# Page-major or partition-major: the row order of the sorted arrays between routing and leaves

## What was changed

Row p of page n of a tree lay at row n*128 + p of the sorted array; it now lies at row p*48 + n. A pair of neighbouring pages is then, for each partition p, one piece of two rows, 2 KB, in DRAM, where it was two pieces of 1 KB that lay 128 KB apart. The loads of pairs and the stores of pairs use the new view. The slot that routing computes, n*128 + p as a whole number, is split into p (bitwise and with 127) and n (shift by 7), and p*48 + n is written as the index for the scatters and gathers. The cast to integers goes to a scratch tile, and three VectorE operations on 128 x 12 elements follow it in each of the 8 chunks.

```diff
+        slot_i = cut(3 * TC * NTREE, 1)[:, 0, :].bitcast(I32).rearrange("p (i t r) -> p i t r", i=3, r=NTREE)
...
                 sp.dma_start(z_d[:, 2 * j:2 * j + 2, :],
-                             sorted_z[r][n * 2 * P:(n + 1) * 2 * P, :].rearrange("(s p) d -> p s d", p=P)
+                             sorted_z[r].rearrange("(p s) d -> p s d", p=P)[:, 2 * n:2 * n + 2, :]
                              ).then_inc(zs_ready[j], 16)
...
-                act.dma_start(sorted_o[r][n * 2 * P:(n + 1) * 2 * P, :].rearrange("(s p) d -> p s d", p=P),
+                act.dma_start(sorted_o[r].rearrange("(p s) d -> p s d", p=P)[:, 2 * n:2 * n + 2, :],
                               o_d[:, 2 * j:2 * j + 2, :]).then_inc(o_stored[j], 16)
...
-                wait_count(dve, slotf_ready, b)
+                wait_count(dve, slotf_ready, 3 * b)
...
-                wait_count(dve, slotf_ready, b + 1)
-                dve.tensor_copy(sloti[:, bass.ds(b * TC, TC), :], slotf).then_inc(slot_ready, 1)
+                wait_count(dve, slotf_ready, 3 * b + 1)
+                dve.tensor_copy(slot_i[:, 0], slotf).then_inc(slotf_ready, 1)
+                wait_count(dve, slotf_ready, 3 * b + 2)
+                dve.tensor_scalar(slot_i[:, 1], slot_i[:, 0], P - 1, None, ALU.bitwise_and)
+                dve.tensor_scalar(slot_i[:, 2], slot_i[:, 0], 7, None, ALU.logical_shift_right).then_inc(slotf_ready, 1)
+                wait_count(dve, slotf_ready, 3 * b + 3)
+                dve.scalar_tensor_tensor(out=sloti[:, bass.ds(b * TC, TC), :], in0=slot_i[:, 1], scalar=float(ST), in1=slot_i[:, 2],
+                                         op0=ALU.mult, op1=ALU.add).then_inc(slot_ready, 1)
```

## What the kernel has to compute

```python
cur = jnp.zeros((N,), jnp.int32)
for _ in range(DEPTH):                                   # 4 levels
    score = jnp.einsum('nd,nd->n', xf, node_w[cur]) + node_b[cur]
    cur = 2 * cur + 1 + (score >= 0).astype(jnp.int32)
sel = jax.nn.one_hot(cur - N_NODES, N_LEAVES, dtype=xf.dtype)
hidden = jax.nn.relu(jnp.einsum('nd,ldh->lnh', xf, w1) + b1[:, None, :]) * sel.T[:, :, None]
out = jnp.einsum('lnh,lho->no', hidden, w2) + sel @ b2
...
attn = jax.nn.softmax(jnp.einsum('bqd,bkd->bqk', q, k) * scale, axis=-1)
return jnp.einsum('bqk,bkd->bqd', attn, v)
```

## Where the time went without the edit

| | |
|---|---|
| time, median of 3 runs | 721.99 us (720.33 to 723.22) |
| profiled execution, its own time | 724.9 us |
| span of the profile | 723.2 us |
| PE busy | 613.5 us (85%) |
| VectorE (DVE) busy | 456.2 us (63%) |
| GpSimd (POOL) busy | 387.3 us (54%) |
| ScalarE (ACT) busy | 265.6 us (37%) |
| DMA moved | 116.85 MB in 68,899 packets |

### Its profile

One profiled execution on the slowest core, in us unless ns is written; L12 is line 12 of the kernel. 1 busy time (PEld: TensorE's weight loads), 2 busy tenths in 40 slices (PEclk: granted clock), 3 DMA queues, 4 the chain that ended last, 5 costly groups with the idle time before them and its releaser, 6 DMA issues. The chain is left out here.

```text
span 723.2 us, 12494 instructions
## 1 busy us (share of the span) xinstructions
PE 613.5 (85%) x3378; PEld 406.8 (56%) x3378; DVE 456.2 (63%) x1328; ACT 265.6 (37%) x683; POOL 387.3 (54%) x478
## 2 busy tenths in 40 slices
PE   2699999999999999975999986524787688887897
PEld 1356666666666666652456665412454455555776
DVE  3566766666666665537566786423576677774677
ACT  1222222222222222211545544012465356665554
POOL 5668864444444444431002656677777474673771
PEclk9699999999999999997999996557999799998999
DMA  4111179930000000001100134149999999998896
GB/s 142 44 45 45 44 294 423 371 153 0 0 0 0 0 0 1 1 0 39 79 0 1 58 142 171 51 151 367 363 342 346 319 348 343 301 357 276 282 340 221
DMA packets 68899, 116.85 MB, mean 162 GB/s; under 512 B 7923, under 2 KB 58867, under 8 KB 66038
## 3 DMA queue, kind: packets, MB, share of 16 engines
q1 hardware_dynamic: 38518, 68.08, 25.8%
q0 software_dynamic: 10752, 29.37, 12.2%
q10 hardware_dynamic: 19584, 18.88, 7.6%
HBM read 53.39 MB, written 54.53 MB: 149 GB/s over the span
## 5 line engine op out<-in xcount | busy, mean ns | idle before, releaser
L1028 PE MATMUL ps<-weights,tab 128*128 128x256 f32 (+1 forms) x384 | 124.1, 459 | 0.5 <-ACT tab L562 0.5
L506 POOL DMA_INDIRECT sorted_z<-big,sloti x96 | 94.7, 986 | 37.6 <-issue 32.1
L989 DVE COPY w_d<-tab 128x387 f32 x144 | 73.0, 549 | 37.1 <-issue 19.7
L441 POOL TENSOR_TENSOR tab<-tab 128x256 f32<-128x256 f32 x32 | 23.3, 727 | 119.8 <-DVE tab L768 119.8
L1034 PE MATMUL ps<-ident,tab 128*128 128x128 f32 x384 | 70.2, 291 | 17.6 <-ACT tab L617 6.1
L1028 PEld LDWEIGHTS ps<-weights,tab 128*128 128x128 f32 x384 | 69.2, 194 | 22.5 <-issue 16.4
L539 POOL DMA_INDIRECT big<-sorted_o,sloti x64 | 60.6, 946 | 36.5 <-issue 18.9
L1034 PE MATMUL ps<-ident,weights 128*128 128x128 f32 x288 | 50.2, 301 | 32.3 <-DMA weights<-sorted_z 32.3
L651 ACT ACTIVATE w_v<-ps,w_d 64x128 f32<-64x128 f32 x144 | 52.1, 362 | 61.0 <-PE ps L1240 56.0
L1028 PE MATMUL ps<-tab,weights 128*128 128x128 f32 (+2 forms) x328 | 68.8, 352 | 2.6 <-ACT tab L600 1.3
L1229 PE MATMUL ps<-w_d,w_v 64*128 64x256 f32 x288 | 52.6, 444 | 18.6 <-ACT w_v L651 18.6
(11 more groups left out here) (185 smaller groups left out, 1124.2 us busy)
## 6 DMA issues: line engine op xcount, KB each, us to landing
sorted_z<-tab SPq DMA_DIRECT2D x12, 1536.0 KB, 20.4
weights<-sorted_z SPq DMA_DIRECT2D x72, 256.0 KB, 4.9
sorted_o<-weights ACTq DMA_DIRECT2D x72, 256.0 KB
tab<-big SPq DMA_DIRECT2D x32, 256.0 KB, 4.3
big<-ffn_b SPq DMA_DIRECT2D x1, 4096.0 KB, 14.5
out<-tab SPq DMA_DIRECT2D x32, 128.0 KB
tab<-ffn_w SPq DMA_DIRECT2D x1, 3096.0 KB, 9.9
tab<-ffn_w2a SPq DMA_DIRECT2D x3, 1032.0 KB, 6.6
```

The lines of the kernel that those rows point to most:

```text
L441: pool.tensor_tensor(w1tmp[:, 0, :], s1_a[:, k % 2, :], u1_a[:, k % 2, :], ALU.mult).then_inc(wt1_ready, 1)
L506: pool.indirect_dma_start(out=sorted_z[r], out_offset=bass.IndirectOffsetOnAxis(ap=sloti[:, t, r:r + 1], axis=0), in_=z2_all[:, t, :], in_ ...
L989: dve.tensor_copy(w_d[:, 2 * (s % WS) + h, :].rearrange("p (s m) -> p s m", s=3), tab3[:, :, bass.ds(s // TP * TSEG + leaf[2 * s + h] * SE ...
L1028: m = pe.matmul(dst, lhs(c), rhs(c), start=start and c == 0, stop=c == DC - 1 if last is None else last, skip_group_check=skip)
```

## On the chip

About level: a run takes 0.39% more time than it did.

The kernel with the change takes 725.36 us (median of 34 runs, 722.01 to 730.51), the kernel before 722.77 us (34 runs, 719.48 to 725.02). The ratio of the runs is 1.0039 with a 95% interval of 1.0026 to 1.0052: 2.8 us slower. (It isn't the quotient of the two medians, which lie 2.6 us apart; in what follows a change in us is always the ratio's.) The profiled execution after is one of the quickest of its kernel (722.4 us, span 720.6 us), the one before one of the slower (724.9 us), so the two spans, which stand the other way round, can't be subtracted; what follows compares stretches of them.

The account below looks back on a forecast made before the run. The leaf stage's steady part was taken to run at PE's and ACT's pace, with DMA deciding only at waits behind bulk tables. -2 us from cheaper pieces and +1 us from index operations gave -1 us: 721 us, range 713 to 727.

Parts of the forecast that it names:

- the operations' term: Routing's tail: reduce, cast, scatter in series, 0.5 us more a chunk, last three chunks through GpSimd; up to +1.5, counted +1 us.
- the term for the pieces: Leaf-stage loads and stores: 2 KB pieces an estimated 10% cheaper, shortening waits on loads and stores; -2 us.
- hidden: Routing's chunks before the last three: PE's work covers the added index operations, so they add nothing.
- the three waits in the chain for a load that stands behind a bulk table: Leaf stage: waits of 15.4, 11.4 and 14.7 us, 41.5 in all; cheaper pieces shorten them by about 1 us.
- The rival: Leaf stage's steady part: 10% dearer row traffic turns it DMA-bound, +0.15 us for each of 72 pairs, near 733; slower 0.19.

## Review

### Why the prediction was wrong

The forecast was a change of -1 us: -2 us from cheaper DMA pieces and +1 us from three more index operations, with 721 us as the likeliest time. Measured were 725.4 us against 722.8 us before, a ratio of 1.0039 (1.0026 to 1.0052), so +2.8 us.

The main cause is the three index operations. With them alone, in the old row order and giving back the old indices, the kernel took 724.3 us against 722.9 us, a ratio of the runs of 1.0030 (1.0012 to 1.0047), +2.2 us. With the group of operations done three times over it took 730.4 us, a ratio of 1.0105 (1.0070 to 1.0139), +7.6 us or 2.5 us a group. The forecast missed by 3.8 us: about 1.2 us of it is the operations' term, about 0.8 us the term for the pieces, and the rest stays open (below).

1. **The step that failed is the term for the operations.** It said that only the last three chunks of routing would feel them, up to 1.5 us, counted as 1, and that earlier chunks hide them behind PE. The part on the last chunks was right: GpSimd's wait ahead of a scatter there grew from 1.36 to 1.85 us, 0.49 us a chunk, and they add 1.2 us in all. What failed is "hidden". GpSimd's own step on the variance, once a chunk (shown for the fourth, fifth, sixth and last chunk), tells how the delay grows. Before:

```profile
393.78 1.05 POOL L516 TENSOR_TENSOR rstd<-vare,mhalf 128x4 f32<-128x4 f32 x1 [5.45 <-DVE vare L904]
...
407.05 1.08 POOL L516 TENSOR_TENSOR rstd<-vare,mhalf 128x4 f32<-128x4 f32 x1 [2.70 <-DVE vare L904]
...
420.19 1.08 POOL L516 TENSOR_TENSOR rstd<-vare,mhalf 128x4 f32<-128x4 f32 x1 [2.91 <-DVE vare L904]
...
445.99 1.04 POOL L516 TENSOR_TENSOR rstd<-vare,mhalf 128x4 f32<-128x4 f32 x1 [3.99 <-DVE vare L904]
```

and after:

```profile
393.89 1.05 POOL L517 TENSOR_TENSOR rstd<-vare,mhalf 128x4 f32<-128x4 f32 x1 [5.49 <-DVE vare L911]
...
407.21 1.08 POOL L517 TENSOR_TENSOR rstd<-vare,mhalf 128x4 f32<-128x4 f32 x1 [2.15 <-DVE vare L911]
...
420.77 1.08 POOL L517 TENSOR_TENSOR rstd<-vare,mhalf 128x4 f32<-128x4 f32 x1 [2.86 <-DVE vare L911]
...
447.20 1.04 POOL L517 TENSOR_TENSOR rstd<-vare,mhalf 128x4 f32<-128x4 f32 x1 [3.99 <-DVE vare L911]
```

   Read by the start times, the delay is 0.11, 0.16, 0.58 and 1.21 us, before the last chunks' slots. Some chunks hide the operations and others don't. The first load of the leaf stage moves from 481.0 to 483.4 us, so half of its 2.4 us comes from the earlier chunks, where nothing was counted.

   The way it takes can be read in the sixth chunk. In VectorE's order the operations on an earlier chunk's slots stand ahead of the step (tile `nbias`) that lets ScalarE normalise this chunk, and PE waits for ScalarE's normalised rows. The timelines of VectorE and PE, before:

```profile
422.30 0.15 DVE L913 SCALAR_TENSOR_TENSOR nbias<-mv,rstd 128x4 f32<-128x4 f32 x1
...
424.72 1.09 PE L1034 MATMUL ps<-ident,tab 128*128 128x128 f32 x8 [0.73 <-ACT tab L617]
```

   and after:

```profile
423.38 0.15 DVE L920 SCALAR_TENSOR_TENSOR nbias<-mv,rstd 128x4 f32<-128x4 f32 x1
...
425.80 1.09 PE L1041 MATMUL ps<-ident,tab 128*128 128x128 f32 x8 [1.19 <-ACT tab L618]
```

   The step on `nbias` falls back by 0.50 us against the variance step of its chunk, and PE's wait grows by 0.46 us. PE could not hide the operations there, because it waited for what stood behind them. With the 2 KB pieces alone, without the operations, this wait was 0.74 us. No run moved the operations behind that step, which would test the reading.

   The Trainium skill, page "VectorE: DVE Perf Modes", section "The TRN2 errata — SBUF-src ops pay a fixed extra latency per instruction", gives (N + 151)/0.96 ns for an fp32 tensor-tensor add, an estimate of 170 ns at N = 12. The trace agrees for these integer operations (0.16 to 0.17 us).

   The 0.17 us that the forecast took for an operation was not the mistake: the place of the operations was.

2. **The term for the DMA had the right sign at best, and was too large.** The pieces did become cheaper: 23.7 bytes per ns of engine time in the stores instead of 21.6, 9% where 10% was taken. With the 2 KB pieces alone the kernel took 721.5 us, a ratio of 0.9983 (0.9966 to 1.0000): -1.2 us, from 0 to -2.5, where -2 was forecast. And with the operations and the new index in both, the kernel with 1 KB loads and stores took 725.4 us and the whole change the same 725.4 us: no gain there that 12 runs show. The reason for the small size is the one given beforehand: in the steady part, where each pair of pages follows the last, PE doesn't wait for loads. Its second-layer matmuls come 2.14 us apart, before (at 531 us) as after. The chain of waits of the changed kernel:

```profile
516.64 0.70 PE ps L1236 x4
518.78 0.70 PE ps L1236 x4
520.92 0.70 PE ps L1236 x4
```

   The cheaper packets hold the DMA engines less (the stores 32.6% at 595 to 655 us instead of 36.0%), and in the steady part the chain waits for no load. What the forecast meant to shorten are the three waits in the chain for a load that stands behind a bulk table, 41.6 us in the profile before (41.5 in the forecast, from rounded terms). Over the profiles they don't follow the pieces: 41.6, 38.6, 38.9 and 37.5 us in the four kernels with 1 KB pieces, 38.0 and 38.8 us in the two with 2 KB. So the 41.6 us that the forecast started from look like a long draw.

3. **The rival did not come about.** Rows of one page now lie 48 KB apart, and 10% dearer row traffic would have made 733 us. The steady part kept its 2.14 us a pair. With the new index but the old 1 KB loads and stores the ratio was 1.0039 (1.0016 to 1.0062), which can't be told from the 1.0030 of the operations alone; a cost of 2 us isn't excluded.

What stays open: the operations alone and the pieces alone add up to +0.13%, and the whole change measured +0.39%. The missing 0.26%, 1.9 us, has an interval of about 2 us either way, put together from those of the three ratios. It may be chance, a small cost of the scattered rows, or a gain of the pieces that is lost beside the new index; 12 runs don't resolve it.

### What to carry to other kernels

A few tiny operations on the way from a result to the DMA that needs it cost most of their latency in each step of a serial chain, and again in some of the chunks whose later work stands behind them on the same engine: price them by the chain, not by the engine's busy share. Cheaper DMA packets give time only where a wait ends on a DMA; here full DMA engines gave none while the compute engines kept their pace. When an effect is below half a per cent, one profile of each kernel can point the wrong way, so compare stretches that repeat, and enlarge the suspect until it stands clear.

### What was not expected of the hardware

TensorE's clock makes the delay in routing larger in some executions. In the profile of the kernel with the three operations alone (old row order, old indices), the sixth and seventh variance steps on GpSimd lie 12.73 us apart, and 11.77 us in the changed kernel, whose routing is the same program but for one operation's operands. The longer stretch goes with a lower granted clock. The table of windows, core 0: the window, us, busy time of PE, PEld, DVE, ACT and POOL (with instructions), granted clock, DMA share, GB/s; this stretch of routing in the changed kernel:

```profile
425.39:430.39 5.00, 3.91 (x29) 3.24 (x30) 4.43 (x16) 2.60 (x5) 4.21 (x6) 1.00 0.54 184
```

and with the operations alone:

```profile
424.14:429.14 5.00, 4.96 (x28) 4.27 (x29) 3.65 (x14) 2.23 (x4) 4.21 (x6) 0.66 0.61 206
```

The timeline of PE for the eight transposes in these stretches, changed kernel:

```profile
427.26 1.09 PE L1158 MATMUL ps<-ident,tab 128*128 128x128 f32 x8
```

and with the operations alone:

```profile
426.20 1.97 PE L1158 MATMUL ps<-ident,tab 128*128 128x128 f32 x8
```

At 0.5 of full speed, the 1.2 GHz level, the eight take 1.97 us instead of 1.09 us. Ahead of the fall PE had been waiting for ScalarE for 1.15 us, and for 1.19 us in the changed kernel, where no fall followed. In the two profiles without the operations this wait was 0.73 and 0.74 us, and no fall followed; of the four with them, where it was 1.15 us or more, three show the fall. So the operations may cost time through the clock as well; that the longer wait brings the fall is not shown by six profiles.

From 455 us to the end of routing the granted clock is 0.50 in every kernel here. The earlier fall costs about 1 us, and that is why routing takes 143.1 us in one profile with the operations and 144.1 us in another. In the profile with the operations, the new index and 1 KB pieces, 145.7 us, the fall at the sixth chunk is there too, and besides it one more low stretch at 365 to 375 us (granted clock 0.83, and 1.00 in the other five), and the third variance step comes 1.7 us later after the second than in the changed kernel.
